# Reordering the last Mamba tile, and three separate buffers for the raw down weights of the first MLP tile

## The chip, the cores and the metric

The kernel runs on one core of a Trainium2 chip. The metric is the device time of one execution in microseconds (us), as the median of several runs. In this document PE is TensorE's matmul row, DVE is VectorE, ACT is ScalarE, POOL is GpSimd, and SP is SyncE, which here only issues DMAs.

## The reference

The input x has 2 batches of 1024 tokens with 512 features, all in 32-bit floats. One call computes `x = x + layernorm(A(layernorm(x)))`, and then `x = x + layernorm(B(layernorm(x)))`.

A is a Mamba2 layer followed by a gated MLP, cut here to what the change touches:

```python
h   = res + mamba2(rmsnorm(res))                      # 4 heads of 128, state 128, chunks of 128 tokens
h2  = rmsnorm(h)
out = h + (silu(h2 @ gate_w.T) * (h2 @ up_w.T)) @ down_w.T    # 512 -> 1792 -> 512

# inside mamba2, per chunk of 128 tokens:
att    = (C @ B.T) * decay(cs)                        # decayed scores
Yd     = att @ (X * dt)
states = (decay_to_end * X * dt).T @ B                # what the chunk adds to the running state
Yo     = exp(cs) * (C @ S_previous)
S_next = exp(cs_end) * S_previous + states
y      = (Yd + Yo + D * X) * silu(z);   return y @ w_out.T
```

The state starts from zero in each batch, so nothing reads the state behind the last chunk of a batch. B is a block of four hyper-connected streams (logits, 50 Sinkhorn iterations on 4x4 matrices, a 128x128 branch product, and a mix of the four streams).

## The kernel before, in words

The 2048 tokens go through in NA = 8 tiles of 256 tokens (a tile has 2 blocks or chunks of 128). Every product that needs the accuracy of 32-bit floats is made of three fast products: each operand is split in a high half (ACT copies it to the fast type, fp32r) and a low half (DVE subtracts the high half from the raw one), and PE adds high x high, low x high and high x low. So each weight block has to be split once before PE can use it.

There are two program blocks, with a barrier of all engines between them (the second `nc.Block()`).

**Block 1: Mamba.** Per tile m the engines work through hand-written lists (`body` on each engine) that overlap the scan of tile m with the input projection of tile m + 1 and the output of tile m - 1. The scan of chunk c is `scan_in` (transposes, cumulative sums, scores), the DVE steps `differences` and `decay_scores`, and `scan_out` (the product with the decayed scores and with the state, line 1134 and 1136, and the product for the chunk's state, line 1141). `y_plus_dx`, `y_gate` (DVE), `y_high` (ACT) and `y_low` (POOL) follow, then `out_proj` (12 matmuls of 512 columns, line 1151), `residual` (DVE, line 895), `square_sum` (ACT), `h_rms` (POOL, lines 436 and 439), `h2_norm` (DVE, line 900), `h2_transpose` (PE, line 1168), `h2t_copy` (ACT, line 593) and the store of the transposed tile (SP, line 339). `out_proj` and `scan_out` write the same bank, so `scan_out(m, 1)` waits for `residual(m, 0)`.

The last tile (m = 7) has no next tile to overlap with. Instead PE runs ahead into the MLP: `early_gates` makes the gate products of the first MLP tile, 12 matmuls of 256 columns each, line 170. Each needs its weight block split (`gate_high` on ACT, line 601; `gate_low` on DVE, line 963), and its silu (`early_silu` on ACT, line 605) frees one of two banks: product i waits for silu i - 2. HEAD = 10 of the 14 products are made in block 1. Silu needs another activation table than exp, and the first silu loads it.

**Block 2: MLP and streams.** The work of all 8 tiles is one sequence of NI = 112 beats (14 hidden blocks per tile). In beat w PE makes `down(w - 1)` (6 matmuls of 512 columns, line 2508), from the second tile on `gate(w + 1)`, and `up(w + 1)` (12 matmuls of 256 columns). DVE makes `gate_up(w)` (line 1534), waits for ACT's `glu_high(w)`, and makes `glu_low(w)` (line 1542). In the first tile (w < 14) DVE then splits weights, `down_low(w + 1)` (line 1500) and `up_low(w + 2)` (line 1495), from what ACT copied in `down_high(w + 1)` and `up_high(w + 2)`. A planner with costs in us lays the stream work (`streams_work`, `advance`) into the beats behind that; the first tile has none. SP goes through `next_down(w)` in order.

The raw down weights `dn_raw` and their low halves `dn_lo` lie **at the same addresses** (`over_raw`), in RING = 3 slots. For block i SP waits until DVE has written the low half, stores it to a scratch tensor in HBM (later tiles read it from there), waits for the product `down(i)` and until the store has landed, and only then loads the raw block i + 3 into the slot.

Block 2 begins with the last four gate products (10 to 13), `up(0)`, and on ACT this list: `up_high(0)`, `gate_silu(10)`, `up_high(1)`, `down_high(0)`, `gate_silu(11)` to `gate_silu(13)`.

Of the kernel before, what the change touches and what calls it, by code (L numbers as in the profile page):

```python
# [25 lines left out]
P = 128  # L26
# [69 lines left out]
def mamba_mlp_mhc(nc, x, w_in, w_dt, conv_w, conv_b, w_out, gate_w, up_w, down_w, ln_w,  # L96
# [9 lines left out]
    with ExitStack() as whole:  # L106
# [69 lines left out]
        with ExitStack() as st:  # L176
# [131 lines left out]
            with nc.Block() as block:  # L308
# [158 lines left out]
                def _(act):  # L467
# [215 lines left out]
                    tok_major(m, 1)  # L683
                    exp_cs(m, 1)
                    y_high(m, 0)
                    x_times_d(m, 1, 1)
                    decays(m, 1)
                    x_weighted(m, 1)
                    early_silu(0)
                    early_silu(1)  # L690
                    gate_high(5, 8)
                    square_sum(m, 0)
                    early_silu(2)
                    early_silu(3)
                    y_high(m, 1)
                    early_silu(4)
                    early_silu(5)
                    gate_high(8, 11)
# [3 lines left out]
                    gate_high(11, NJ)  # L702
                    h2t_copy(m)
                    early_silu(8)
                    early_silu(9)

                @block.vector
                def _(dve):
# [134 lines left out]
                    def decay_scores(m, q, c):  # L843
                        dve.wait_ge(e_ready, m * CA + c + 1)
                        if not (isinstance(m, int) and m * CA + c == 0):
                            dve.wait_ge(xw_ready, m * CA + c)
                        v.tensor_tensor(wk[:, :], heads(decay[:, :])[:, :, P - 1], dtv[:, q, c * H:c * H + H],
                                        ALU.mult).then_inc(wk_ready, 1)
                        dve.wait_ge(g_done, m * CA + c + 1)
                        dve.wait_ge(wk_ready, m * CA + c + 1)  # L850
                        for hh in range(H):
                            ins = v.scalar_tensor_tensor(decay[:, hh * P:hh * P + P], b_g[:, hh * P:hh * P + P],
                                                         dtv[:, q, c * H + hh:c * H + hh + 1],
                                                         decay[:, hh * P:hh * P + P], ALU.mult, ALU.mult)
                        ins.then_inc(m_ready, 1)
# [110 lines left out]
                    def body(m, q, before, nxt, nxt2):  # L966
# [15 lines left out]
                        if last:  # L982
                            h2_split_low(dve, v, 0)
                            gate_low(0, 2)
# [21 lines left out]
                        if last:  # L1006
                            gate_low(2, 4)
                        differences(m, 1)
                        if nxt2:
                            rms_out(m + 2, q)  # L1010
                        decay_scores(m, q, 1)
                        if last:
                            gate_low(4, 7)
                        residual(m, q, 0)
# [4 lines left out]
                        state_update(m, q, 1)  # L1019
                        if nxt:  # L1020
                            xbc_silu(m + 1, 1 - q, 2)
# [5 lines left out]
                        if last:  # L1027
                            gate_low(7, 10)
# [10 lines left out]
                    gate_low(10, 12)  # L1039
                    h2_norm(NA - 1)  # L1040
                    gate_low(12, NJ)

                @block.tensor
                def _(pe):
# [83 lines left out]
                    def scan_out(m, c):  # L1128
# [10 lines left out]

                        pe.wait_ge(xw_ready, m * CA + c + 1)  # L1140
# [90 lines left out]
                    scan_out(m, 0)  # L1231
                    h2_transpose(m - 1)
                    scan_in(m, 1, 1, False)
                    early_gates(0, 2)
                    out_proj(m, 0)
                    scan_out(m, 1)
                    early_gates(2, 6)
                    out_proj(m, 1)
                    early_gates(6, 8)
                    h2_transpose(m)  # L1240
                    early_gates(8, HEAD)


        with ExitStack() as st:
# [6 lines left out]
            dn_lo, dn_raw = over_raw(st, "dn", [P, RING, D])  # L1251
# [235 lines left out]
            with nc.Block() as block:  # L1487

                @block.vector
                def _(dve):  # L1490
# [7 lines left out]
                    def down_low(j):  # L1498
                        dve.wait_ge(dh_ready, j + 1)
                        v.tensor_tensor(dn_lo[:, j % RING, :], dn_raw[:, j % RING, :],  # L1500
                                        dn_hi[:, j, :].bitcast(F32), ALU.subtract).then_inc(dl_ready, 1)
# [600 lines left out]
                    up_low(1)  # L2102
                    down_low(0)
                    for w in range(NI):
# [10 lines left out]
                        if w < NJ:  # L2115
# [4 lines left out]
                            if w == 3:  # L2120
                                setup()
# [15 lines left out]
                def _(sp):  # L2137
                    def load_down(i):
                        s = i % RING
                        if i < NJ:  # L2140
                            sp.dma_start(dn_raw[:, s, :], down_w[:, i, :]).then_inc(dr_in[s], 16)
                        else:
                            sp.dma_start(dn_lo[:, s, :].bitcast(F32), lo_scr[i % NJ]).then_inc(dr_in[s], 16)

                    def next_down(i):
# [4 lines left out]
                        if i + RING < NI:  # L2150
                            sp.wait_ge(down_done, i + 1)
                            if i < NJ:
                                sp.wait_ge(dl_out[s], 16 * (i // RING + 1))
                            load_down(i + RING)
# [155 lines left out]
                def _(act):  # L2310
# [8 lines left out]
                    def down_high(j):  # L2319
                        act.wait_ge(dr_in[j % RING], 16 * (j // RING + 1))  # L2320
                        a.copy(dn_hi[:, j, :], dn_raw[:, j % RING, :]).then_inc(dh_ready, 1)
# [128 lines left out]

                    up_high(0)
                    gate_silu(HEAD)
                    up_high(1)
                    down_high(0)
                    for i in range(HEAD + 1, NJ):
# [178 lines left out]
```

## Time and profile before

| | |
|---|---|
| median of 3 runs | 927.77 us (927.58 to 929.04) |
| profiled execution | 927.04 us, its span 925.0 us |
| granted TensorE clock, mean | 0.944 of full speed |
| busy, share of the span | PE 86%, DVE 85%, ACT 47%, POOL 17% |
| the barrier between block 1 and block 2 | at 324.6 us of the span |
| first gate-up product of beat 0, of beat 14 | at 333.12 and 382.62 us |
| last matmuls of the MLP | near 830 us, a tail of DVE work follows |

The profile is of one execution. A busy PE row is not a PE at its peak, since matmuls are pipelined: what counts is the distance from one start to the next. An idle time in brackets behind a row names what the engine waited for at last. Line numbers are those of the kernel before.

### The profile page before, as it was taken

Reading aid. Unit: us, or ns where it says so; the run is one execution under the profiler, and the core shown is the slowest. Engines: PE = TensorE matmul, PEld = TensorE weight load, DVE = VectorE, ACT = ScalarE, POOL = GpSimd, SP = SyncE. Lnnn points to the kernel's source line nnn. Section 1 sums busy time; section 2 is a strip of 40 time slices with the busy share of each in tenths; the row PEclk is TensorE's granted clock in tenths of the full one; section 3 lists DMA queues with packets and bytes.
Section 4 is the critical chain, followed back from the end, with each engine's and each line's share of the span. In section 5 each row is a group of like instructions: output and inputs, shape, how many; then the busy total and the mean of one; then the engine's idle time right before and its main releaser. Section 6 shows DMA issues by size and latency. Waiting matters only on the chain.

```text
span 925.0 us, 18172 instructions
## 1 busy us (share of the span) xinstructions
PE 795.1 (86%) x5480; PEld 713.3 (77%) x5480; DVE 782.0 (85%) x3806; ACT 435.0 (47%) x1125; POOL 161.7 (17%) x286
## 2 busy tenths in 40 slices
PE   7799999999997897999999999999999999991000
PEld 7688788788785786899999999989999899980000
DVE  6898888888887456658899899899899899999987
ACT  6456556556557444332232641651562643633263
POOL 2223123123112000100100200100122121221233
PEclk9899999999999999999999999999999999995555
DMA  8102011011016054542322332324365453532454
GB/s 326 64 24 69 1 70 68 0 68 45 3 43 250 35 173 122 148 156 58 104 59 68 104 103 62 101 69 126 88 142 148 94 126 115 115 69 47 80 99 94
DMA packets 40629, 86.38 MB, mean 93 GB/s; under 512 B 4832, under 2 KB 7520, under 8 KB 40032
## 3 DMA queue, kind: packets, MB, share of 16 engines
q1 hardware_dynamic: 34064, 73.58, 24.6%
q0 software_dynamic: 6480, 11.80, 7.7%
q8 instruction: 37, 0.61, 0.3%
q14 instruction: 48, 0.39, 0.1%
HBM read 57.31 MB, written 16.25 MB: 80 GB/s over the span
## 4 chain that ended last, share of the span: by engine, by line
PE 40%; DVE 14%; ACT 4%; DMA 4%; issue 2%; POOL 0%; SPq 0%; POOLq 0%; DVEq 0%; ACTq 0%
PE bank L170 26%; PE bank L2508 12%; DMA down_lo_scr<-dn_lo 2%; DVE colv L1856 2%; DVE colv L1859 2%; DVE pm L1862 2%; DVE rowv L1849 2%; DVE pm L1852 2%; DVE rowv L1846 1%; ACT prod L2401 1%; DMA dn_raw<-in_down_w 1%; PE bank L2532 1%; PE bank L2522 1%; DVE ybr L1895 1%; ACT L2333 1%
## 5 line engine op out<-in xcount | busy, mean ns | idle before, releaser
L170 PE MATMUL bank<-h_hi,up_hi 128*128 128x256 f32 x448 | 128.8, 287 | 4.2 <-DVE up_lo L1495 4.2
L170 PE MATMUL bank<-h_hi,gate_hi 128*128 128x256 f32 x448 | 127.9, 285 | 1.5 <-ACT th_early L2333 0.8
L170 PE MATMUL bank<-h_lo,up_hi 128*128 128x256 f32 x448 | 126.7, 283 | 0.0
L170 PE MATMUL bank<-h_hi,up_lo 128*128 128x256 f32 x448 | 126.6, 283 | 0.0
L170 PE MATMUL bank<-h_hi,gate_lo 128*128 128x256 f32 x448 | 125.4, 280 | 0.0
L170 PE MATMUL bank<-h_lo,gate_hi 128*128 128x256 f32 x448 | 124.9, 279 | 0.0
L2340 ACT CAST g_hi<-th 128x256 fp32r<-128x256 f32 x100 | 40.5, 405 | 138.0 <-DVE th L1534 135.6
L1077 PE MATMUL bank<-u_hi,win_hi 128*128 128x256 f32 x320 | 98.5, 308 | 3.4 <-DVE u_lo L753 1.6
L2333 ACT ACTIVATE th<-bank 128x256 f32<-128x256 f32 x100 | 38.3, 383 | 120.5 <-PE bank L170 119.3
L2508 PE MATMUL bank<-dn_hi,g_hi 128*128 128x512 f32 x224 | 90.1, 402 | 2.9 <-DVE g_lo L1542 2.6
L1077 PE MATMUL bank<-u_hi,win_lo 128*128 128x256 f32 x320 | 91.1, 285 | 0.0
L170 PEld LDWEIGHTS bank<-h_hi,up_hi 128*128 128x128 f32 x448 | 85.3, 190 | 7.4 <-DVE up_lo L1495 7.2
L1077 PE MATMUL bank<-u_lo,win_hi 128*128 128x256 f32 x320 | 91.0, 284 | 0.0
L170 PEld LDWEIGHTS bank<-h_hi,gate_hi 128*128 128x128 f32 x448 | 84.4, 188 | 6.0 <-ACT th_early L2333 1.0
L2508 PE MATMUL bank<-dn_lo,g_hi 128*128 128x512 f32 x224 | 88.4, 395 | 0.0
L2508 PE MATMUL bank<-dn_hi,g_lo 128*128 128x512 f32 x224 | 87.8, 392 | 0.0
L170 PEld LDWEIGHTS bank<-h_hi,gate_lo 128*128 128x128 f32 x448 | 84.2, 188 | 4.1 <-issue 0.5
L170 PEld LDWEIGHTS bank<-h_lo,up_hi 128*128 128x128 f32 x448 | 85.6, 191 | 0.0
L170 PEld LDWEIGHTS bank<-h_hi,up_lo 128*128 128x128 f32 x448 | 85.4, 191 | 0.1
L170 PEld LDWEIGHTS bank<-h_lo,gate_hi 128*128 128x128 f32 x448 | 84.2, 188 | 0.0
L1856 DVE TENSOR_REDUCE colv<-pm 128x8 f32<-128x32 f32 x400 | 76.3, 203 | 1.9
L1859 DVE RECIPROCAL colv<-colv 128x8 f32<-128x8 f32 x400 | 74.4, 197 | 1.9
(260 smaller groups left out, 2134.6 us busy)
## 6 DMA issues: line engine op xcount, KB each, us to landing
dn_lo<-down_lo_scr SPq DMA_DIRECT2D x98, 256.0 KB, 2.7
mix<-prod POOLq DMA_DIRECT2D x32, 256.0 KB, 3.6
x_t<-in_x SPq DMA_DIRECT2D x8, 512.0 KB, 4.0
h_scr<-h SPq DMA_DIRECT2D x8, 512.0 KB, 2.6
h2t_scr<-h2t SPq DMA_DIRECT2D x8, 512.0 KB, 2.9
h_first<-h2t_scr SPq DMA_DIRECT2D x8, 512.0 KB, 4.1
hm<-h_scr SPq DMA_DIRECT2D x8, 512.0 KB, 3.6
xs<-in_x SPq DMA_DIRECT2D x8, 512.0 KB, 4.6
```

Source lines behind the costliest of these rows:

```text
L170: ins = t_.matmul(out, wv[:, j, k * P:k * P + P], hv[:, m % 2, k, :], start=(n == 0), stop=(n == 3 * KD - 1))
L1077: ins = t_.matmul(bank[:, c * TA:c * TA + TA], wv[:, k, col:col + P], uv[:, k, :], start=(n == 0), stop=(n == 3 * KD - 1))
L1846: s.done(v.tensor_reduce(row, by_row(p4), AX.X, ALU.add))
L1849: s.done(v.reciprocal(row, row))
L1852: s.done(v.scalar_tensor_tensor(by_row(p4), row_b(u), SCALE_UP, by_row(p4), ALU.mult, ALU.mult))
L1856: s.done(v.tensor_reduce(col_v(u), by_col(p4), AX.X, ALU.add))
L1859: s.done(v.reciprocal(col, col))
L1862: s.done(v.scalar_tensor_tensor(flat_i(p4), col_b(u), 1.0 if k == SINK - 1 else SCALE_UP, flat_i(p4), ALU.mult, ALU.mult))
L1895: ins = v.scalar_tensor_tensor(dst, src, wgt, dst, ALU.mult, ALU.add)
L2333: a.activation(th_of(i), b_gate[i % 2][:, 0:TA], ACT.Silu).then_inc(th_ready, 1)
L2340: a.copy(g_hi[:, q, :], th_of(i)).then_inc(gh_ready, 1)
L2508: ins = t_.matmul(b_down[t][:, :], gv[:, q, t * P:t * P + P], wv, start=(j == 0 and n == 0), stop=(j == NJ - 1 and n == 2))
```

## The change

1. Last Mamba tile. On PE the gate products are dealt out singly: one before `h2_transpose(6)`, one before and one after `out_proj(7, 0)`, three behind `scan_out(7, 1)`, three behind `out_proj(7, 1)`, and one behind `h2_transpose(7)` (before: 2, 4, 2 and 2). DVE splits gate blocks in another order, so that `h2_norm(6)`, `residual(7, 0)` and `h2_norm(7)` stand earlier among them. ACT's list is reordered likewise, and its last silu moves behind the barrier.
2. The state behind the last chunk is no longer computed: the product of line 1141, ACT's `x_weighted`, DVE's state weights and `state_update` are left out for chunk 1 of tile 7.
3. First MLP tile. `dn_raw` gets three buffers of its own, the two slots of `mix` and one of `prod`, which the stream work uses only later. `dn_lo` keeps its place. The wait for the product and for the landed store, ahead of a raw load, goes from SP's queue; `down_low(j)` on DVE has it in its place, for the slot that it overwrites.
4. `setup()` (ten small DVE instructions) moves from beat 3 to before `down_low(0)`, and ACT's list at the start of block 2 puts `down_high(0)` behind `gate_silu(12)`.

```diff
@@ -681,28 +681,27 @@
...
         tok_major(m, 1)
+        y_high(m, 0)
         exp_cs(m, 1)
-        y_high(m, 0)
         x_times_d(m, 1, 1)
         decays(m, 1)
-        x_weighted(m, 1)
         early_silu(0)
         early_silu(1)
-        gate_high(5, 8)
+        gate_high(5, 7)
+        early_silu(2)
+        gate_high(7, 10)
         square_sum(m, 0)
-        early_silu(2)
+        y_high(m, 1)
         early_silu(3)
-        y_high(m, 1)
         early_silu(4)
+        gate_high(10, 12)
         early_silu(5)
-        gate_high(8, 11)
+        gate_high(12, NJ)
         square_sum(m, 1)
...
         early_silu(7)
-        gate_high(11, NJ)
+        early_silu(8)
         h2t_copy(m)
-        early_silu(8)
-        early_silu(9)
 
@@ -844,10 +843,13 @@
...
                 dve.wait_ge(xw_ready, m * CA + c)
-            v.tensor_tensor(wk[:, :], heads(decay[:, :])[:, :, P - 1], dtv[:, q, c * H:c * H + H],
-                            ALU.mult).then_inc(wk_ready, 1)
+            keeps_state = not (isinstance(m, int) and m * CA + c == NA * CA - 1)
+            if keeps_state:
+                v.tensor_tensor(wk[:, :], heads(decay[:, :])[:, :, P - 1], dtv[:, q, c * H:c * H + H],
+                                ALU.mult).then_inc(wk_ready, 1)
             dve.wait_ge(g_done, m * CA + c + 1)
-            dve.wait_ge(wk_ready, m * CA + c + 1)
+            if keeps_state:
+                dve.wait_ge(wk_ready, m * CA + c + 1)
             for hh in range(H):
@@ -981,7 +983,7 @@
...
                 h2_split_low(dve, v, 0)
-                gate_low(0, 2)
+                gate_low(0, 1)
             if before:
@@ -1004,20 +1006,22 @@
...
             if last:
-                gate_low(2, 4)
+                gate_low(1, 2)
             differences(m, 1)
+            if last:
+                gate_low(2, 5)
             if nxt2:
...
             decay_scores(m, q, 1)
+            residual(m, q, 0)
             if last:
-                gate_low(4, 7)
-            residual(m, q, 0)
+                gate_low(5, 8)
             if nxt:
...
                     pass
-            state_update(m, q, 1)
             if nxt:
+                state_update(m, q, 1)
                 xbc_silu(m + 1, 1 - q, 2)
@@ -1025,7 +1029,7 @@
...
             if last:
-                gate_low(7, 10)
+                gate_low(8, 12)
 
@@ -1036,9 +1040,8 @@
...
         residual(NA - 1, 1, 1)
-        gate_low(10, 12)
+        gate_low(12, NJ)
         h2_norm(NA - 1)
-        gate_low(12, NJ)
 
@@ -1137,6 +1140,8 @@
...
 
+            if isinstance(m, int) and m * CA + c == NA * CA - 1:
+                return
             pe.wait_ge(xw_ready, m * CA + c + 1)
@@ -1229,16 +1234,18 @@
...
         scan_out(m, 0)
+        early_gates(0, 1)
         h2_transpose(m - 1)
         scan_in(m, 1, 1, False)
-        early_gates(0, 2)
+        early_gates(1, 2)
         out_proj(m, 0)
+        early_gates(2, 3)
         scan_out(m, 1)
-        early_gates(2, 6)
+        early_gates(3, 6)
         out_proj(m, 1)
-        early_gates(6, 8)
+        early_gates(6, 9)
         h2_transpose(m)
-        early_gates(8, HEAD)
+        early_gates(9, HEAD)
 
@@ -1248,7 +1255,8 @@
...
 dn_hi = sb(st, "dn_hi", [P, NJ, D], F32R)
-dn_lo, dn_raw = over_raw(st, "dn", [P, RING, D])
+dn_lo = sb(st, "dn_lo", [P, RING, D], F32R)
+dn_raw = [mix[:, 0, :], mix[:, 1, :], prod[:, 0, :]]
 hm = sb(st, "hm", [P, CA, D])
@@ -1497,7 +1505,10 @@
...
             dve.wait_ge(dh_ready, j + 1)
-            v.tensor_tensor(dn_lo[:, j % RING, :], dn_raw[:, j % RING, :],
+            if j >= RING:
+                dve.wait_ge(down_done, j - RING + 1)
+                dve.wait_ge(dl_out[j % RING], 16 * (j // RING))
+            v.tensor_tensor(dn_lo[:, j % RING, :], dn_raw[j % RING],
                             dn_hi[:, j, :].bitcast(F32), ALU.subtract).then_inc(dl_ready, 1)
@@ -2100,6 +2111,7 @@
...
         up_low(1)
+        setup()
         down_low(0)
@@ -2117,8 +2129,6 @@
...
                     up_low(w + 2)
-                if w == 3:
-                    setup()
                 if w == 6:
@@ -2138,7 +2148,7 @@
...
             if i < NJ:
-                sp.dma_start(dn_raw[:, s, :], down_w[:, i, :]).then_inc(dr_in[s], 16)
+                sp.dma_start(dn_raw[s], down_w[:, i, :]).then_inc(dr_in[s], 16)
             else:
@@ -2147,10 +2157,14 @@
...
                 sp.dma_start(lo_scr[i], dn_lo[:, s, :].bitcast(F32)).then_inc(dl_out[s], 16)
-            if i + RING < NI:
+            if NJ <= i + RING < NI:
                 sp.wait_ge(down_done, i + 1)
...
                     sp.wait_ge(dl_out[s], 16 * (i // RING + 1))
+                kept = i + RING - NJ
+                if kept < NJ:
+                    sp.wait_ge(dl_out[kept % RING], 16 * (kept // RING + 1))
+            if i + RING < NI:
                 load_down(i + RING)
@@ -2318,7 +2332,7 @@
...
             act.wait_ge(dr_in[j % RING], 16 * (j // RING + 1))
-            a.copy(dn_hi[:, j, :], dn_raw[:, j % RING, :]).then_inc(dh_ready, 1)
+            a.copy(dn_hi[:, j, :], dn_raw[j % RING]).then_inc(dh_ready, 1)
 
@@ -2448,11 +2462,14 @@
...
 
+        gate_silu(HEAD - 1)
         up_high(0)
...
         up_high(1)
+        gate_silu(HEAD + 1)
+        gate_silu(HEAD + 2)
         down_high(0)
-        for i in range(HEAD + 1, NJ):
+        for i in range(HEAD + 3, NJ):
             gate_silu(i)
```

## Rows read from the trace of the kernel before

**Rows 1.** Stretches: window, us; busy PE, PEld, DVE, ACT, POOL; granted clock; DMA share, GB/s.
```profile
301.87:305.82 3.95, 3.95 (x13) 2.68 (x13) 0.00 (x0) 0.50 (x2) 0.00 (x0) 0.57 0.02 4
333.12:382.62 49.50, 42.83 (x268) 36.50 (x267) 29.94 (x66) 21.04 (x42) 0.00 (x0) 1.00 0.43 129
700.00:710.00 10.00, 10.00 (x74) 9.38 (x73) 9.76 (x45) 2.71 (x6) 1.89 (x3) 1.00 0.38 110
```

**Rows 2.** PE in order of time: start, us, line, operands, count, idle before.
```profile
286.89 1.02 PE L1141 MATMUL bank<-xw,xb_tok 128*128 128x512 f32 x2
...
289.45 1.09 PE L1168 MATMUL bank<-ident,h 128*128 128x128 f32 x8 [1.54 <-DVE h L900]
...
292.40 0.68 PE L170 MATMUL bank<-h_hi,gate_hi 128*128 128x256 f32 x1
...
301.87 1.73 PE L1134 MATMUL bank<-decay,xb_tok 128*128 128x512 f32 x2 [3.37 <-DVE h L895]
...
305.82 0.68 PE L170 MATMUL bank<-h_hi,gate_hi 128*128 128x256 f32 x1
...
311.82 0.40 PE L1151 MATMUL bank<-wout_hi,y_hi 128*128 128x512 f32 x1
...
314.56 0.28 PE L170 MATMUL bank<-h_hi,gate_hi 128*128 128x256 f32 x1
...
320.02 1.09 PE L1168 MATMUL bank<-ident,h 128*128 128x128 f32 x8 [2.50 <-DVE h L900]
...
329.91 0.38 PE L170 MATMUL bank<-h_hi,gate_hi 128*128 128x256 f32 x1 [0.81 <-ACT th_early L2333]
...
337.44 0.40 PE L2508 MATMUL bank<-dn_hi,g_hi 128*128 128x512 f32 x1
...
340.26 0.40 PE L2508 MATMUL bank<-dn_hi,g_hi 128*128 128x512 f32 x1
...
362.07 0.97 PE L2540 MATMUL bank<-wlog,meanc 128*128 128x24 f32 x8
```

**Rows 3.** DVE in order of time.
```profile
299.72 1.29 DVE L963 TENSOR_TENSOR gate_lo<-gate_raw,gate_hi 128x512 fp32r<-128x512 f32 x2 [1.99 <-ACT gate_hi L601]
...
307.98 0.68 DVE L863 TENSOR_TENSOR y<-bank,xd 128x512 f32<-128x512 f32 x1
...
318.48 0.69 DVE L963 TENSOR_TENSOR gate_lo<-gate_raw,gate_hi 128x512 fp32r<-128x512 f32 x1 [2.43 <-ACT gate_hi L601]
...
333.12 0.42 DVE L1534 TENSOR_TENSOR th_early<-th_early,bank 128x256 f32<-128x256 f32 x1 [2.82 <-PE bank L170]
...
335.75 0.41 DVE L1534 TENSOR_TENSOR th_early<-th_early,bank 128x256 f32<-128x256 f32 x1
...
346.00 1.03 DVE L1523 TENSOR_SCALAR eye<-eye,sg 128x4 f32<-128x4 f32 x4
```

**Rows 4.** ACT in order of time.
```profile
295.93 1.28 ACT L558 ACTIVATE xw<-xb_tok,wk 128x128 f32<-128x128 f32 x4 [0.98 <-DVE wk L847]
...
297.23 1.28 ACT L605 ACT_TABLE_LOAD   x1
...
324.62 0.62 ACT L2317 CAST up_hi<-up_raw 128x512 fp32r<-128x512 f32 x1 [0.28 <-PEq L308]
```

**Rows 5.** POOL in order of time.
```profile
310.19 1.29 POOL L430 TENSOR_TENSOR y_lo<-y,y_hi 128x512 fp32r<-128x512 f32 x1 [14.32 <-ACT y_hi L575]
...
316.56 0.69 POOL L439 TENSOR_TENSOR rh<-msq,halfc 128x2 f32<-128x2 f32 x1
```

**Rows 6.** SP's DMA issues in order of time.
```profile
322.31 0.33 SPq L339 DMA_DIRECT2D h2t_scr<-h2t  x1
```

**Rows 7.** The chain that ended last, in the first MLP tile: start, us, what.
```profile
340.29 3.40 DMA down_lo_scr<-dn_lo
```

**Rows 8.** DMA issues, 324 to 383 us: count, KB each, median us to landing.
```profile
dn_raw<-in_down_w SPq DMA_DIRECT2D x14, 256.0 KB, 3.1
down_lo_scr<-dn_lo SPq DMA_DIRECT2D x13, 256.0 KB, 3.4
```

## The prediction

> **What bounds the kernel now.** I read the stretches view first, to see where PE is not packed. Behind the first MLP tile it is: a stretch such as 700 to 710 us has PE busy for all of it at full clock [rows 1], and nothing in the change touches that part, so whatever the change saves ahead of it moves it as a whole. Two places ahead of it are not packed: the last Mamba tile with the start of block 2, and the first MLP tile, which takes 49.50 us from the first gate-up product to that of beat 14 with PE busy for 42.83 us [rows 1].
>
> Then PE in order of time, for the idle times. In the last Mamba tile it waits 3.37 us ahead of `scan_out(7, 1)` for h, 2.50 us ahead of `h2_transpose(7)` for the normed h, 1.54 us ahead of `h2_transpose(6)`, and in block 2 0.81 us for a silu [rows 2]. VectorE in order of time says why h was late: in its list `residual(7, 0)` and `h2_norm(7)` stood behind low halves that waited 1.99 and 2.43 us for ScalarE's copies [rows 3]. After the 3.37 us the granted clock of the next 3.95 us is 0.57, between 1.2 and 2.4 GHz and nearer the lower [rows 1]; at full clock this work is 3.95 x 0.57 = 2.25 us.
>
> For the first MLP tile the chain of waits is plain: again and again it runs through a store of `dn_lo`, as the 3.40 us one at 340.29 [rows 7]. A store takes 3.4 us at the median and the raw load behind it 3.1 us [rows 8], and they follow one another because they share a slot. An unstalled beat, from one down product to the next, is 340.26 - 337.44 = 2.82 us of PE [rows 2], while the mean beat is 49.50 / 14 = 3.54 us [rows 1].
>
> **Part 1, the last Mamba tile.** I rebuild PE's list from the end of `scan_out(7, 0)` at 286.89 + 1.02 = 287.9 [rows 2]. Pieces: one gate product is 1.40 us, and 0.4 us more behind the scan's matmuls, since the four from 305.82 to 311.82 take 6.00; an output projection is 314.56 - 311.82 = 2.74; transposes and `scan_in` together 292.40 - 289.45 = 2.95 [rows 2]. `scan_out(7, 1)` is 2.25 us less the dropped state product, a second matmul of 1.02 us span of which pipelining leaves some 0.45: I take 1.8 (between 1.2 and 2.25).
>
> Gate 0 goes into the 1.54 us in which PE waited for `h2_norm(6)`, so the transposes start at 289.6 instead of 289.45 (bounds: 289.45 and 289.9). From there: transposes and `scan_in` to 292.55; gate 1, 1.8, to 294.35; projection to 297.1; gate 2 to 298.5; `scan_out` to 300.3; gates 3 to 5, 4.6, to 304.9; projection to 307.65; gates 6 to 8, 4.2, to 311.85; the transposes of tile 7 at 311.85 instead of 320.02. Gate 9 ends at 311.85 + 1.1 (transposes [rows 2]) + 1.5 = 314.45. The store of the transposed tile was issued 322.31 - 320.02 = 2.29 us behind the transposes' start and takes 0.33 [rows 2, 6], now until 314.5; the barrier costs 0.28 [rows 4]. Block 2 starts at 314.8 instead of 324.62 [rows 4]: **9.8 us**.
>
> That holds if nobody is late for PE:
> - `residual(7, 0)` has 1.4 us, gate 2, between the projection's end at 297.1 and `scan_out` at 298.5, and needs some 0.2 of latency and 0.68 (the length of such an instruction [rows 3]). It no longer stands behind copies.
> - Gate 2 needs the first silu. Its table load of 1.28 us stood behind `x_weighted`, which waited 0.98 and took 1.28 [rows 4]. Without both, the load runs from about 294.95 to 296.2 and the silu is there 0.5 us ahead of 297.1. If this fails PE waits for the remainder and no more.
> - The gated y: from `y_plus_dx` at 307.98 to the end of `y_low` at 310.19 + 1.29 are 3.5 us [rows 3, 5]. It starts at 300.5 now, so the projection could start at 304.0; PE is in its gates until 304.9.
> - The norm: `h_rms` ended at 316.56 + 0.69 = 317.25, 2.7 us behind the projection's end at 314.56 [rows 2, 5]. Now 307.65 + 2.7 = 310.35, and 0.9 for the two instructions of `h2_norm`: 311.25, against PE's arrival at 311.85. This is the thinnest cover; when it is gone each tenth costs a tenth.
>
> The state's work that goes off ScalarE and VectorE was in their waits; it counts only through the silu above.
>
> **Part 2, start of block 2.** Before: 333.12 - 324.62 = 8.50 us [rows 3, 4], of which 0.81 is the wait for silu 11 [rows 2], which stood behind `down_high(0)` and so behind a DMA. With the silus ahead of it the wait goes, with some 0.3 of pipeline tail and restart around it: **1.1 us** (bounds 0.8 and 1.2), which puts the first gate-up product at 314.8 + 7.4 = 322.2. The silu moved behind the barrier is needed by gate 11 only, one product of 1.4 us later. `setup` is ten instructions, the four dearest 1.03 us together [rows 3], about 2 us in all. VectorE idled 2.82 us before 333.12 [rows 3], and `down_low(0)` is first needed a beat after that; without this cover it would cost at most its 2 us.
>
> **Part 3, the first MLP tile.** Load j + 3 now follows the low half of block j directly, a bit over two beats (some 7 us) ahead of its use, against 3.1 us to land. Even the first of them, behind SP's loads for the streams, has one beat to spare. So the store and the load leave the chain. What is late next? VectorE's own beat is 335.75 - 333.12 = 2.63 us [rows 3], PE's is 2.82: PE. The added wait sits on VectorE, ahead of `down_low`, with `up_low` and the next `gate_up` and `glu_low` queued behind, and PE waiting for those. It asks for a store issued three beats, 8.4 us, before, which takes 3.4, and for a down product finished a beat before: it costs nothing.
>
> From the first gate-up product to that of beat 14 PE has 13 pairs of down and up, 13 x 2.82 = 36.7; one more up and gate 14, 1.4 each; the means of the logit weights, 0.97 busy, taken as 0.9 [rows 2]; and a first wait for `glu_low(0)`, 0.3. That is 40.7 against 49.50: **8.8 us**. The lower bound of the gain is that PE's idle time alone goes: 49.50 - 42.83 = 6.7 [rows 1].
>
> **The sum.** 9.8 + 1.1 + 8.8 = 19.7 us. The profiled execution is 927.04: 907.3. The median of the runs shown, 927.77, lies 0.7 above it, so I predict 908.1.
>
> A rule of the Trainium skill would set PE's pace otherwise: "TensorE: Matmul & The Clock Gate", section "Wait — 56ns, not 53.3ns?", gives a start-to-start of the columns over 2.4 GHz plus about 2.5 ns. That makes 12 x 109 + 6 x 216 ns = 2.60 us of a beat, an estimate from the page. The trace has 2.82 at a granted clock of 1.00, so it disagrees here.
>
> **The rivals.**
> - *VectorE sets the beat.* If PE's beat were shorter than VectorE's once it isn't stalled, the beat would be 2.63: 13 x 0.19 = 2.5 us more gain, 905.6. Against it: 2.82 is a beat in which PE has no idle time. The page's rule would give this result.
> - *A link of the last Mamba tile is late*, silu, h or norm. Each is 0.5 to 1 us, and a long wait costs the clock as well, as the 3.95 - 2.25 = 1.7 us of before: 2 to 4 us less, 910 to 912. The covers of 0.5 and 0.6 us speak for it.
> - *The first tile stays bound by its transfers*, because loads and stores now crowd (DMA share 0.43 before [rows 1], about 0.55 at 2.82 us a beat): parts 1 and 2 only, 927.8 - 10.9 = 916.9. Against it are 7 us of lead for a load of 3.1.
> - *Slower than before.* The wait on the landed store holds VectorE in order, and with it gate-up work that SP's wait never held. To eat the 10.9 us of parts 1 and 2 the beat would have to exceed 3.54 + 10.9 / 14 = 4.3 us; with three beats between store and wait this begins when a store takes 13 us. At 15 us the beat is 5: 927.8 - 10.9 + 14 x (5.0 - 3.54) = 937. The median of 3.4 speaks against it.
> - *It doesn't do what it says*: the loads are still held by something in SP's queue, and the reordering only moves the same wait. 927 to 928.
>
> **How the numbers follow.** My forecast (906.5 to 910) has 0.74, the first rival 0.04, the late link 0.13, the tile still bound by transfers 0.05, slower 0.02, no effect 0.02. The likeliest gives 908.1. The range goes from 905.0, below the first rival, to 912.5, above the late link, and leaves out under 1 in 10 and my own misses at its edges. A change under 0.2%, 1.9 us, can't be told from none here: faster 0.96, same 0.02, slower 0.02.
>
> **What would show it.** PE's wait ahead of `scan_out(7, 1)` is gone or under 0.3 us, and the granted clock there is 1.00; the transposes of tile 7 start near 311.9, SP's first load of block 2 near 314.8; no wait for a silu in block 2; first gate-up product near 322.2, that of beat 14 near 363; raw loads leave the chain, and `dn_hi` hardly waits for a DMA. A PE wait above 0.5 us in any of these, or beats above 2.9 us, would prove the corresponding part wrong; a saving ahead of beat 14 that is larger than that of the end would prove the first paragraph wrong.

## The result

| | before | changed |
|---|---|---|
| median of the runs beside each other | 928.39 us (927.58 to 929.04, 4 runs) | 906.76 us (905.83 to 908.12, 4 runs) |
| ratio of the changed kernel to the one before, 95% interval | | 0.9764 (0.9741 to 0.9787) |
| profiled execution, its span | 927.04 us, 925.0 | 906.29 us, 904.6 |
| mean granted clock | 0.944 | 0.945 |

So the change takes 21.6 us off, between 19.8 and 24 by the interval; the two profiled executions are 20.75 apart. The prediction had 19.7 less than the profile, and 908.1 for the median.

The stretches view of the changed kernel, with the columns of [rows 1], cut at the start of `scan_out(7, 0)`, of `scan_out(7, 1)`, at its end, at SP's first load of block 2, and at the gate-up products of beats 0 and 14:

```profile
284.72:298.54 13.82, 13.16 (x82) 10.70 (x83) 11.29 (x25) 11.08 (x26) 3.45 (x4) 1.00 0.65 256
298.54:300.36 1.82, 1.82 (x11) 1.34 (x11) 1.55 (x3) 1.82 (x4) 0.00 (x0) 1.00 0.04 9
300.36:314.53 14.17, 13.63 (x106) 12.91 (x104) 6.65 (x11) 7.46 (x19) 2.73 (x3) 1.00 0.09 37
314.53:321.95 7.42, 7.38 (x63) 7.41 (x64) 3.65 (x13) 3.44 (x8) 0.00 (x0) 1.00 0.98 319
321.95:362.69 40.74, 40.69 (x268) 37.01 (x267) 28.76 (x56) 20.15 (x42) 0.00 (x0) 1.00 0.55 169
```

PE is busy for 95% or more of each of the five, and the granted clock is 1.00 in all. `scan_out(7, 1)` takes 1.82 us at full clock, where [rows 1] has 3.95 at 0.57. The first MLP tile takes 40.74 us in place of 49.50 [rows 1], with PE busy for 40.69 of them.

PE in order of time, the rows that answer to [rows 2] (the line numbers are those of the changed kernel: 1137 is the first product of `scan_out`, 1156 `out_proj`, 1173 the transposes):

```profile
298.54 1.10 PE L1137 MATMUL bank<-decay,xb_tok 128*128 128x512 f32 x2 [0.43 <-DVE h L897]
...
304.57 0.39 PE L1156 MATMUL bank<-wout_hi,y_hi 128*128 128x512 f32 x1
...
311.55 1.04 PE L1173 MATMUL bank<-ident,h 128*128 128x128 f32 x8
```

Of the 3.37 us ahead of `scan_out(7, 1)` 0.43 is left, and the 2.50 ahead of the transposes and the 1.54 of tile 6 are gone. The chain that ended last, over the first MLP tile, is summed up in the first line of its view:

```profile
by line: PE bank L170 49.1%; PE bank L2525 45.8%; PE bank L2557 2.0%; DVE g_lo L1553 1.1%; DVE th_early L1545 1.1%; ACT g_hi L2354 1.0%; issue 0.2%
```

No DMA stands in it, where the store of `dn_lo` was in [rows 7]. The rows of the moved waits, from DVE, POOL and SP in order of time:

```profile
310.29 0.88 DVE L902 TENSOR_SCALAR h<-h,rh 128x512 f32<-128x512 f32 x2 [0.86 <-POOL rh L439]
...
321.95 0.42 DVE L1545 TENSOR_TENSOR th_early<-th_early,bank 128x256 f32<-128x256 f32 x1 [1.22 <-PE bank L170]
...
362.69 0.42 DVE L1545 TENSOR_TENSOR th<-th,bank 128x256 f32<-128x256 f32 x1 [2.91 <-PE bank L170]
...
302.71 1.62 POOL L430 TENSOR_TENSOR y_lo<-y,y_hi 128x512 fp32r<-128x512 f32 x1 [7.81 <-ACT y_hi L575]
...
314.53 0.90 SPq L2151 DMA_DIRECT2D mix<-in_down_w  x2
```

### The profile page after: what moved, and what is told of

It reads as the page before. It is cut to its first block, busy times and chain, and to the rows that moved or that the text cites. A ratio compares the mean times of both kernels' runs of the same rounds, so it can differ in the third digit from the quotient of the medians.

```text
span 904.6 us, 18167 instructions
## 1 busy us (share of the span) xinstructions
PE 789.4 (87%) x5478; PEld 712.7 (79%) x5478; DVE 780.3 (86%) x3800; ACT 432.0 (48%) x1121; POOL 162.2 (18%) x286
## 4 chain that ended last, share of the span: by engine, by line
PE 45%; DVE 10%; DMA 4%; ACT 3%; issue 2%; POOL 0%; POOLq 0%; DVEq 0%; ACTq 0%
PE bank L170 28%; PE bank L2525 14%; DMA mix<-prod 4%; DVE colv L1867 1%; DVE colv L1870 1%; DVE pm L1873 1%; DVE rowv L1860 1%; DVE pm L1863 1%; ACT prod L2415 1%; DVE rowv L1857 1%; PE bank L2549 1%; PE bank L2539 1%; DVE ybr L1906 0%; ACT L2347 0%; ACT L2370 0%
```

## The experiments

Four lengths are read from the trace of every kernel, since they hardly move from one profile to the next while the median does by 1 or 2 us. **Block 1 tail** is from the start of `scan_out(7, 0)` to SP's first load of block 2, **head** from there to the first gate-up product, **tile** from there to that of beat 14, **rest** to the end of the span. Each kernel's ratio is to runs of the kernel before on the same chip.

| kernel | block 1 tail | head | tile | rest | span | median us | ratio (95%) |
|---|---|---|---|---|---|---|---|
| before | 39.53 | 8.52 | 49.50 | 542.4 | 925.0 | 928.39 | |
| changed | 29.81 | 7.42 | 40.74 | 541.9 | 904.6 | 906.76 | 0.9764 (0.9741 to 0.9787) |
| e1 block 1's part alone (order and omission) | 29.79 | 7.42 | 49.51 | 542.8 | 913.9 | 915.55 | 0.9892 (0.9862 to 0.9921) |
| e2 buffers alone | 42.49 | 7.85 | 42.62 | 542.1 | 919.4 | 920.01 | 0.9933 (0.9911 to 0.9956) |
| e3 shared slots, deferred wait | 29.79 | 7.48 | 41.17 | 543.5 | 906.7 | 907.97 | 0.9804 (0.9776 to 0.9831) |
| e4 own buffers, SP's old wait | 29.79 | 7.43 | 48.34 | 542.0 | 911.8 | 914.19 | 0.9874 (0.9846 to 0.9902) |
| e5 last state dropped alone | 36.31 | 7.43 | 49.25 | 542.2 | 922.6 | 924.04 | 0.9944 (0.992 to 0.9969) |
| e6 changed, state kept | 36.45 | 7.48 | 40.72 | 541.5 | 910.5 | 912.34 | 0.9834 (0.9797 to 0.9871) |
| e7 changed, setup back | 29.77 | 7.43 | 42.62 | 542.6 | 908.5 | 909.44 | 0.9799 (0.9763 to 0.9835) |
| e8 changed, ScalarE's list back | 29.81 | 7.90 | 40.73 | 541.8 | 905.6 | 908.4 | 0.9793 (0.9757 to 0.983) |
| e9 changed, again | 29.77 | 7.49 | 40.72 | 542.2 | 905.6 | 907.05 | 0.9768 (0.9746 to 0.9789) |
| e10 before, again (one run) | 39.45 | 8.12 | 49.21 | 542.9 | 926.6 | 928.52 | |
| e11 buffers and setup | 38.73 | 7.91 | 40.73 | 541.8 | 913.6 | 917.05 | 0.9885 (0.9858 to 0.9911) |

In the block 1 tail of each profile the clock can be priced: over windows of half a us, the window's length times one minus its granted clock, added up. This estimate is 1.7 us in the kernel before, e5, e6, e10 and e11, 5.1 in e2, and nothing in the seven kernels that have both the new order and the omission. It is an upper bound of what the clock costs, since a part of such a stretch can lie in a wait.

### The parts alone: e1, e2 and e11

e1 is the kernel before with the diff of block 1 (the new order and the omission of the last state) and `gate_silu(HEAD - 1)` at the start of block 2, and nothing else.

> The kernel before with the new order of the last Mamba tile alone (and the dropped state of the last chunk, and the last silu behind the barrier); raw down weights, setup and the rest of ScalarE's list as before. Theory, the parts add up: block 2 starts near 314.5 us as in the changed kernel, the wait for silu 11 (0.8 us) and the 49.5 us of the first MLP tile stay; 10 us faster in all. Rival, the parts share a wait: less than 8 us or more than 12, since a shift of the start changes what the first MLP tile waits for.

Measured: 10 us faster (7 to 13 by the interval), block 2 at 314.19 us, tile 49.51. The parts add up; one more thing is worth a note: the head is 7.42 us, as in the changed kernel, though ScalarE's list there is the old one but for its first silu. e8 below takes this up.

e2 is the kernel before with this alone:

```diff
-dn_lo, dn_raw = over_raw(st, "dn", [P, RING, D])
+dn_lo = sb(st, "dn_lo", [P, RING, D], F32R)
+dn_raw = [mix[:, 0, :], mix[:, 1, :], prod[:, 0, :]]
 ...
+if j >= RING:                      # in down_low(j), on VectorE
+    dve.wait_ge(down_done, j - RING + 1)
+    dve.wait_ge(dl_out[j % RING], 16 * (j // RING))
 ...
-if i + RING < NI:                  # in next_down(i), on SP
+if NJ <= i + RING < NI:
 ...
```

> The kernel before with the three separate buffers alone, the waits moved to VectorE with them; setup stays in beat 3. Theory: the first MLP tile takes 40.7 us plus at most 1 us for setup, which PE's slack of about 1.4 us in a beat takes up for the most part, in place of 49.5; 8 to 9 us faster. Rival, part 3 works only with setup moved: up to 2 us more, 6.8 us faster.

Measured: tile 42.62, so the rival is right, and the theory's "at most 1 us for setup" is wrong. And the block 1 tail is 3 us longer than before, with the same code. The granted clock tells it: the stretches view of e2, for `scan_out(7, 1)`, for the start of the gate behind it, and from the transposes of tile 7 to block 2:

```profile
301.10:305.57 4.47, 4.47 (x12) 2.92 (x13) 0.00 (x0) 0.50 (x2) 0.00 (x0) 0.50 0.02 4
305.57:307.00 1.43, 1.43 (x5) 0.91 (x4) 0.40 (x2) 0.00 (x0) 0.00 (x0) 0.50 0.00 0
320.59:326.79 6.20, 5.51 (x32) 5.31 (x32) 1.14 (x2) 2.44 (x6) 0.00 (x0) 0.72 0.41 169
```

and the last of these stretches in the kernel before:

```profile
320.02:324.60 4.58, 3.90 (x32) 3.69 (x32) 1.15 (x2) 2.33 (x6) 0.00 (x0) 1.00 0.56 229
```

Both come behind an idle time of 2.50 us. After the one the clock was 1.00, after the other 0.72. That is 1.6 us. The other 1.3 us lie between the start of `scan_out(7, 1)` and the transposes, 19.5 us in e2 and 18.15 before, and they are the clock again: `scan_out(7, 1)` took 4.47 us at 0.50, against 3.95 at 0.57 [rows 1], and the gate behind it ran at 0.50 until 307.0, where the kernel before had 1.00 from 305.82. e10 and e11 were run for this.

e10 is the kernel before, unchanged.

> The kernel before once more, for one look. From scan_out(7, 0) to block 2's first load it took 39.53 us in its first profile, and the same code took 42.49 in the kernel with the buffers alone, where the granted clock fell a second time. Theory E, the old order's two long waits (3.4 and 2.5 us) each may or may not be followed by a stretch at the lower clock: 39.5 or 42.5 us here, or about 37.5 if neither is. Rival, the buffers lengthen block 1: 39.5 us.

Measured: 39.45 us, as the first time. Alone that would speak for the rival. But e11, with the old order and the buffers, has 38.73:

> The kernel before with the three buffers and with setup moved, in the old order of the last Mamba tile. The parts add up: first MLP tile 40.7 us (42.6 with the buffers alone), head 7.4 to 8.5 with the landing of the first raw block, so 8 to 9 us faster than before; from scan_out(7, 0) to block 2 39.5 or 42.5 us by theory E.

Its tile is 40.73 us and its head 7.91: together with e2, setup is the difference of 42.62 and 40.73. So nothing shows that the buffers lengthen block 1; what differs is where the clock falls, and how often. Less the price of the clock given under the table, the five tails of the old order are 37.8 (before), 37.7 (e10), 37.4 (e2), 37.0 (e11) and, without the state, 34.6 (e5). In e11 it fell earlier, in these stretches:

```profile
289.00:292.00 3.00, 2.97 (x20) 2.76 (x20) 2.97 (x8) 1.84 (x5) 0.00 (x0) 0.74 0.47 188
292.00:295.00 3.00, 3.00 (x14) 1.97 (x14) 1.48 (x5) 2.63 (x7) 1.45 (x2) 0.69 0.95 325
...
302.08:304.36 2.28, 2.28 (x12) 1.56 (x13) 0.00 (x0) 0.50 (x2) 0.00 (x0) 1.00 0.00 0
```

The first two follow idle times of 1.36 and 1.54 us of PE. The last is the whole of `scan_out(7, 1)` with its state product, at full clock behind an idle time of 2.52 us: 2.28 us, which is what the prediction had worked out from the 3.95 at 0.57 (2.25). Theory E holds in its main point (the old order has stretches at the lower clock in changing places), but not in its list of values, since it had not thought of a fall behind the shorter waits.

### Why the first MLP tile was slow: e3 and e4

e3 is the changed kernel with raw and low halves at one address again, without the added waits on VectorE, and with this in `next_down(i)`:

```diff
+def refill(k):
+    sp.wait_ge(down_done, k + 1)
+    if k < NJ:
+        sp.wait_ge(dl_out[k % RING], 16 * (k // RING + 1))
+    load_down(k + RING)
 ...
+if 1 <= i <= NJ - RING:
+    refill(i - 1)              # one block later than before
+if NJ - RING <= i < NI - RING:
+    refill(i)
```

> The changed kernel with the raw and low halves at one address again, three slots, but SP waits one block later: it stores the low half of block i and then waits for product and landed store of block i - 1, not of block i, before it loads block i + 2. Theory A, the shared address was the price (the prediction's wording): beats stay near 3.5 us, the first MLP tile near 49 us. Theory B, the price was that SP, in order, waited for the landing of the store that it had just issued, so that the next store could only follow after 3.4 us and 0.4 us of issuing: with the wait deferred the tile takes 41 to 44 us, since a load then follows the product of block i - 1 and comes about 1.2 us later than VectorE wants it, of which PE's slack hides most.

e4 is the changed kernel, with `if i + RING < NI:` in place of `if NJ <= i + RING < NI:` in `next_down`, and so SP's two waits for every block; the waits on VectorE stay.

> The changed kernel with its separate buffers, but SP waits again for the product and the landed store of block i before it loads raw block i + 3. Theory B (SP's in-order wait on the store just issued is the price): the first MLP tile goes back to 47 to 50 us with the separate buffers in place, beats of 3.5 to 3.8 us. Theory A (the shared address is the price): near 41 us.

Measured: 41.17 us with the shared address, 48.34 with separate buffers. Theory B. SP's waits in e4 over that tile, longest first in total (who waited for whom, us in total, times, longest):

```profile
SPq L2163 <- DMA down_lo_scr<-dn_lo: 31.8, 11, 3.6
```

and in the changed kernel and in e3, where SP waits mostly for the engines that make its data or free its slots:

```profile
SPq L2159 <- DVE dn_lo L1511: 22.7, 13, 3.0
```

```profile
SPq L2155 <- DVE dn_lo L1507: 14.1, 11, 3.0
SPq L2147 <- PE bank L2523: 10.9, 11, 1.6
```

SP's own issues in e4 show the loop that set the pace, raw load, store, and the next load only when that store has landed:

```profile
336.41 0.33 SPq L2151 DMA_DIRECT2D mix<-in_down_w  x1
336.78 0.59 SPq L2159 DMA_DIRECT2D down_lo_scr<-dn_lo  x1
340.12 0.33 SPq L2151 DMA_DIRECT2D mix<-in_down_w  x1
340.49 0.43 SPq L2159 DMA_DIRECT2D down_lo_scr<-dn_lo  x1
```

A turn is 340.12 - 336.41 = 3.71 us: 3.34 from the store's issue until its landing lets the next load go, and the 0.37 from that load's issue to the next store's. With one block of delay the same waits, on the same addresses, cost 0.4 us of the tile in all. (The rest of e3, 543.5 us, is the longest in the table; whether its edit has a part in that is not known.)

### Setup and ScalarE's list: e7 and e8

e7 has `if w == 3: setup()` back in the loop, and not ahead of `down_low(0)`.

> The changed kernel with the ten small VectorE instructions of setup in beat 3 again. Theory: the first MLP tile takes 1.5 to 2 us longer than 40.7, as it did with the buffers alone (42.6), because VectorE's beat of 2.63 us has only 0.2 us of slack against PE's 2.82 and the product waits for the low half behind it. Rival: PE's slack inside the beat hides it, under 0.5 us, and the 1.9 us of the buffers alone had another cause.

Measured: tile 42.62, 1.88 us longer, the same as e2 to a hundredth. DVE in order of time shows beat 3, from one gate-up product to the next:

```profile
331.15 0.41 DVE L1545 TENSOR_TENSOR th_early<-th_early,bank 128x256 f32<-128x256 f32 x1
...
334.80 1.03 DVE L1534 TENSOR_SCALAR eye<-eye,sg 128x4 f32<-128x4 f32 x4
335.87 0.42 DVE L1545 TENSOR_TENSOR th_early<-th_early,bank 128x256 f32<-128x256 f32 x1
```

The beat is 4.72 us, 2.1 more than VectorE's 2.62. PE waits 1.4 us for the low halves behind it, and what PE has as slack by then is small, since VectorE had not run ahead. At its new place the ten instructions lie in VectorE's wait, and the head of e7 (7.43) is no shorter than the changed kernel's (7.42).

e8 has ScalarE's list back: `up_high(0)`, `gate_silu(10)`, `up_high(1)`, `down_high(0)`, then the other silus, behind `gate_silu(9)`.

> The changed kernel with ScalarE's list at the start of block 2 as before, the copy of the first raw down block ahead of silu 11. The first raw load landed 3.0, 3.7 and 4.3 us behind its issue in three kernels; PE asks for silu 11 some 4.3 us behind the barrier, and copy and silu take about 1.0. Theory D: what the order is worth is set by this landing, 0 to 0.8 us, and 0 where it lands within 3.3 us. Rival: a fixed 1.1 us, as the prediction's term has it.

Measured: head 7.90, 0.5 us longer. ACT in order of time in e8:

```profile
318.88 0.62 ACT L2335 CAST dn_hi<-mix 128x512 fp32r<-128x512 f32 x1 [1.11 <-DMA mix<-in_down_w]
319.40 0.38 ACT L2347 ACTIVATE th_early<-bank 128x256 f32<-128x256 f32 x1
```

The raw block landed 3.7 us behind its issue at 315.15 (in e1 3.05 and no cost, before 4.33 and 0.81 us of wait [rows 2]). Theory D: the order is an insurance against that landing. The seven profiles with the old list have heads of 7.42 (e1), 7.43 (e5), 7.85 (e2), 7.90 (e8), 7.91 (e11), 8.12 (e10) and 8.52 (before); so it is worth 0 to 1.1 us, by the execution. They follow the landing closely. ScalarE's copy of the first raw block started 3.69 (e2), 3.73 (e8), 3.74 (e11), 3.96 (e10) and 4.35 us (before) behind SP's issue, and each of these five heads is 4.16 or 4.17 us longer than that. In e1 and e5 the copy started after 3.07 and 2.77 us, and their heads are those of the new list.

### The state behind the last chunk: e5 and e6

e5 is the kernel before without it (`return` ahead of the product of line 1141 for that chunk, and no `x_weighted`, weights and `state_update`). It leaves out nothing that the output needs.

> The kernel before without the state behind the last chunk (TensorE's product, ScalarE's four scalings, VectorE's weights and update), in the old order. Theory C, the state sat on the path: ScalarE reaches the first silu and the gate copies 2.3 us earlier, so residual(7, 0) no longer waits 1.3 us for them and scan_out(7, 1) starts near 299.5 instead of 301.87 us; with the clock not falling it ends near 301.3 instead of 305.8, and block 2 starts 4 to 5 us earlier. Rival, the prediction's wording that this work was in waits: under 1 us.

Measured: 4.4 us faster by the medians, 5.2 by the ratio (3 to 7), the block 1 tail 3.2 us shorter. `scan_out(7, 1)` starts 14.55 us behind `scan_out(7, 0)`, 16.80 before, and the clock is 1.00 behind it; the clock fell in the last stretch instead (0.72 from 317 to 323 us). Theory C. The row on DVE that answers to [rows 3], ahead of the residual:

```profile
299.83 1.29 DVE L965 TENSOR_TENSOR gate_lo<-gate_raw,gate_hi 128x512 fp32r<-128x512 f32 x2 [0.75 <-ACT gate_hi L601]
301.04 0.68 DVE L897 TENSOR_TENSOR h<-bank,h 128x512 f32<-128x512 f32 x1
```

e6 is the changed kernel with the state computed, in the places where the kernel before had it.

> The changed kernel with the state behind the last chunk computed again. Theory C: the scalings stand ahead of the first silu and wait for weights that stand behind three low halves on VectorE, so gate 2 comes some 3 us late, the product takes 0.5, and the update holds y back by another 2: block 2 starts 4 to 7 us later than in the changed kernel, and the order alone is worth 3 to 6 us. Rival (the prediction's wording): 1 to 2 us later, from the table load alone.

Measured: the block 1 tail is 36.45 us, 6.6 longer than the changed kernel's, and its span 5.9 us longer (910.5 against 904.6; ratios 0.9834 against 0.9764). Theory C again, at the upper end. ACT in order of time:

```profile
296.43 1.28 ACT L558 ACTIVATE xw<-xb_tok,wk 128x128 f32<-128x128 f32 x4 [2.10 <-DVE wk L847]
297.72 1.28 ACT L605 ACT_TABLE_LOAD   x1
299.02 0.66 ACT L605 ACTIVATE th_early<-bank 128x256 f32<-128x256 f32 x2
```

and what PE waits for in that stretch:

```profile
PE bank L170 <- ACT th_early L605: 4.3, 2, 3.1
```

Behind the longer of these waits, 3.07 us and a gate product before `scan_out(7, 1)`, the clock fell, as it does in no other kernel with the new order:

```profile
301.35:305.00 3.65, 3.65 (x14) 2.35 (x13) 0.85 (x2) 2.55 (x6) 0.00 (x0) 0.65 0.00 0
```

So the new order without the omission is worth 39.53 - 36.45 = 3.1 us, the omission in the old order 3.2, and both together 9.7. The kernel before, e5 and e6 each carry a price of the clock of 1.7 us, the changed kernel none. Less that price the tails are 37.8, 34.6, 34.7 and 29.8: 3.1 for the order, 3.2 for the omission, and 8.0 for both. So of the 3.4 us that the two are worth together beyond their sum, about half is the clock, which stays up only when both are there. The other half is waits that only both remove: singly they run into the next item of a list.

### The changed kernel again: e9

> The changed kernel once more, for the size of the gain: 20 us, ratio 0.976 to 0.980. From the start of scan_out(7, 0) to block 2's first load 29.8 us, as in every kernel with the new order so far (29.77 to 29.81), head 7.4, first MLP tile 40.7.

Measured: as expected, 21.5 us faster.

## Why the prediction was right, and where it was wrong

**Part 1, right in size: 9.8 us forecast, 9.72 measured** (39.53 - 29.81). The transposes of tile 7 start at 311.55, forecast 311.85; block 2 at 314.53, forecast 314.8, and 0.35 of that is that this execution reached `scan_out(7, 0)` earlier. The covers were thinner than worked out. `y_low` ended at 302.71 + 1.62 = 304.33, 0.24 us ahead of the projection at 304.57 and not 0.9: POOL's subtraction took 1.62 us beside VectorE's two at 301.90, 1.29 before [rows 5]. `h2_norm` ended at 310.29 + 0.88 = 311.17, 0.38 ahead of the transposes and not 0.6. The residual came 0.43 us late for `scan_out(7, 1)`, where "gone or under 0.3" had been the test: the test was missed, by the cover and not by the order. The projection ended at 296.7, but VectorE reached the residual only at 297.61. DVE and POOL in order of time:

```profile
293.90 2.75 DVE L965 TENSOR_TENSOR gate_lo<-gate_raw,gate_hi 128x512 fp32r<-128x512 f32 x3
296.57 1.12 DVE L854 SCALAR_TENSOR_TENSOR decay<-bank,dtv,decay 128x128 f32<-128x128 f32 x4
297.61 0.68 DVE L897 TENSOR_TENSOR h<-bank,h 128x512 f32<-128x512 f32 x1
...
293.60 1.30 POOL L425 TENSOR_TENSOR c_dec<-xbc,ecs 128x512 f32<-128x512 f32 x1
```

The three subtractions of `gate_low(2, 5)` took 2.75 us in place of about 1.9: the first alone 1.55, the others 0.68 each. The first was issued at 293.90, in the middle of POOL's instruction, which ran until 294.90. It was 1.55 us in e1, 1.54 in e6 and 1.53 in e9 too. Without these 0.85 us the residual would have been there before PE wanted it. The sum had taken durations from rows of instructions that ran beside nothing on POOL.

**The step in part 1 that failed** is the sentence that the state's work "was in their waits; it counts only through the silu". It did count through the silu, but far more than that sentence lets a reader think: e5 and e6 put 3.2 us on it in the old order and 6.6 in the new one, of which about 1.7 is the fall of the clock and 4.9 the waits. In the new order VectorE's weights for it would stand behind three low halves, ScalarE's scalings behind those, the table load behind them, and gate 2 behind that.

**The clock.** The prediction used the clock only to size `scan_out`, 2.25 us at full clock from 3.95 at 0.57; e11 measured 2.28. It did not say that the falls come in changing places in the old order. Of the five profiles with it (before, e2, e5, e10, e11) the clock fell behind the 2.5 us wait of tile 7 in two (e2, e5), behind the long wait ahead of `scan_out(7, 1)` in three (before, e2, e10), and in e11 behind two shorter ones. In the seven with the new order and the omission block 2 is reached 29.77 to 29.81 us behind `scan_out(7, 0)`. So 1.7 of the 9.72 us of part 1 is the clock, and that the forecast was met to 0.1 us owes something to luck: it was made from, and is compared with, one profile in which the clock fell once, as it did in e10; from the tail of e2, 42.49, the same change would have gained 12.7. The changing places fit with the runs of the kernel before spreading over 924.13 to 931.63 us on the chips used and those of the changed one over 905.83 to 908.12; that the clock makes the whole of that spread was not tested.

**Part 2, right in size: 1.1 forecast, 1.10 measured** (8.52 - 7.42), but as a fixed term it was wrong, and this close a hit is luck: against the head of e10, 8.12, it would have been 0.7. The wait is set by when a DMA lands, and e1, without the reordering, got all 1.1, e8 0.6 of it.

**Part 3, right in size: 8.8 forecast, 8.76 measured.** PE's rebuilt list came to 40.7, and the tile takes 40.74 with one wait of 0.2 us, for `glu_low(0)`. The beat stayed at 2.82 us (first down products at 337.56, 340.38 and 343.20), so the rival in which VectorE's 2.63 sets the beat did not come, nor the 2.60 that the prediction had worked out from the page of the Trainium skill, "TensorE: Matmul & The Clock Gate" (section "Wait — 56ns, not 53.3ns?"). The added wait on VectorE cost nothing: no row of VectorE waits for a DMA or for PE's down product in that tile. Transfers crowd as forecast (DMA share 0.55 in the stretch above).

**The mechanism of part 3 was named wrongly.** "They follow one another because they share a slot" does not survive e3 and e4. With three slots, sharing allows three beats for store, product and load. What cost 7 to 8 us (6.9 by e2, 7.6 by e4 against the changed kernel) was the order in SP's queue: the wait for the store just issued stood ahead of the next block's store, so that every block took a whole store landing. The number came out right because both readings remove the same wait. The profile of the kernel before already held this: SP waited 36.0 us in 12 waits for that store.

```profile
SPq L2153 <- DMA down_lo_scr<-dn_lo: 36.0, 12, 4.3
```

**Setup** was "about 2 us in all" and hidden at its new place: right. But the sum did not say what it had cost at the old one: the 8.8 us of part 3 hold 1.9 for it once the transfers are gone (e7, and e2 against e11) and 6.9 for the transfers. Taken in the other order it is 7.6 for the transfers (e4 against the changed kernel) and about 1.2 for setup (before against e4, which differ in the buffers too). A forecast for the buffers alone would have been that much too high, as the expectation of e2 was.

**The sum.** 9.72 + 1.10 + 8.76 = 19.6 of the 20.4 us between the two spans. The other 0.8, 0.35 ahead of `scan_out(7, 0)` and 0.5 in the rest, lie in parts that the change leaves as they were; there the profiles differ by up to 3 us (284.2 to 287.4) and 2 us (541.5 to 543.5) anyway. Everything behind beat 14 moved as a whole, as the first paragraph had it.

## What to carry to other kernels

A queue that waits for the landing of what it has just issued goes at the pace of one landing per item, however many buffers stand behind it: put the wait one item later before you spend memory on more buffers. In a hand-written list, what an engine does for nobody is dear by what stands behind it, not by its own length, and reordering pays in full only when those items go too. Where PE waits 1.4 to 3.4 us at a time, as in the kernel before, count the possible fall of the clock as part of the wait's price, and as noise in the comparison.

## What was not expected of the hardware

- The granted clock behind one and the same idle time of PE differed between executions: 2.50 us of waiting were followed by 0.72 in two profiles and by 1.00 in three, 2.5 to 3.4 us ahead of `scan_out` by 0.50, 0.56, 0.57 and 1.00; in e11 it was 0.74 and 0.69 from 289 to 295 us, behind waits of 1.36 and 1.54 us, and in e6 0.65 from 301.35 us, behind a wait of 3.07 us and a gate product.
- The first raw block of 256 KB landed 3.05, 3.7 and 4.33 us behind its issue in three kernels that issue it from the same place.
- PE's start-to-start in the packed tile is 0.12 us for 256 columns and 0.23 for 512 at a granted clock of 1.00 (changed kernel, 337.56 to 340.38 us). By the formula of the Trainium skill that the prediction weighed ("TensorE: Matmul & The Clock Gate", section "Wait — 56ns, not 53.3ns?") it would be 0.109 and 0.216, an estimate from the page; the trace is 10% and 7% above.
- VectorE and POOL seem to have held each other up. A 128x512 subtraction of VectorE with two inputs in SBUF takes 0.68 us, but 1.53 to 1.55 when issued in the middle of POOL's 1.30 us instruction; the 128x4 one of `wk`, 0.15 elsewhere, took 0.92 in the kernel before (294.98 to 295.90, POOL busy 294.58 to 295.87). POOL's own subtraction took 1.62 to 1.64 beside VectorE's two (changed kernel, e1, e9), 1.29 alone. That it is the pairing which does this was read from these rows and not tested by itself. The Trainium skill has a rule that fits, in "GPSIMD Engine Reference" (section "1. Specifications", the row on SBUF interfaces): GpSimd shares its SBUF interfaces with VectorE, and VectorE instructions with two inputs in SBUF contend for them.
